# Weights and the first keys loaded as f32 by hardware DMA and cast on chip, in place of casting DMAs, on eight cores

## What was changed

The first loads are taken from the casting queue. SyncE loads the four weight matrices and the 1024 key rows of group 0 as f32 pieces of 512 KB, in order of use, into buffers that are still free: the space of two feed-forward weights, the ring, the residual tile and the space of w. ScalarE and VectorE cast each piece to bf16, among their other work. The rows of group 0 serve as its values as they are, and TensorE transposes them for z and the scores; the transposed tiles are stored to the bf16 copy in DRAM for later groups. The first 512 of these rows, still in f32, are also group 0's residual. GpSimd's list of casting DMAs starts when the last piece has been cast; it holds the other loads of before, less group 0's transposed x, the four matrices and the residual, and the rows of group 0 come behind the feed-forward weights. The second half of m goes tile by tile, and the second half of w comes behind group 0's values. Residual loads of later groups and the stores of the last group's output go from GpSimd to SyncE. The diff, cut:

```diff
-                put(ring if e < RB else acc, ring_out if e < RB else acc_out, (name, h, e),
-                    by_act if e % 2 == 0 else by_dve)
+    def product(name, h, n_ring):
+        for e in range(8):
             for j in range(4):
                 put(ring, ring_out, ("s", g, t, j), "exp")
-    setup("m", "m_act", "m_dve")
+    product("m", 0, RB)
+    product("m", 1, 8)
+    for c in range(2):
+        for j in range(4):
+            for h in range(2):
+                put(ring, ring_out, ("x0", c, j, h), "x0_act" if h == 0 else "x0_dve")
     for f in range(8):
         z(0, f)
     scores(0, range(2))
-    setup("w", "w_act", "w_dve")
+    product("w", 0, 8)
     for g in range(NG):
         if g > 0:
             scores(g, range(1, 2 * g + 2))
...
             put(ring, ring_out, ("t", g, c, j), "turn_dve" if j % 2 == 0 else "turn_act")
         for e in range(8):
             put(acc, acc_out, ("av", g, e), "ot_act" if e % 2 == 0 else "ot_dve")
+        if g == 0:
+            product("w", 1, 8)
         for j in range(4):
             for h in range(2):
                 put(ring, ring_out, ("wo", g, j, h), "x1")
...
+def load_count(n):
+    return n // SLOTS + (1 if n % SLOTS >= MADE else 0)
+def pair_pieces(a, b):
+    out = []
+    for i in range(4):
+        out += [(a, 2 * i, None), (b, 2 * i, 0), (a, 2 * i + 1, None)]
+    return out + [(b, 2 * i, 1) for i in range(4)]
+QK = pair_pieces("q", "k")
+VO = pair_pieces("v", "o")
+BY_ACT = QK[1::2] + [("x", b, None) for b in (1, 3, 5, 7)] + VO[1:12:2]
+BY_DVE = QK[0::2] + [("x", b, None) for b in (0, 2, 4, 6)] + VO[0:12:2] + VO[12:]
+CAST = {p: ("cast_act", i + 1) for i, p in enumerate(BY_ACT)}
+CAST.update({p: ("cast_dve", i + 1) for i, p in enumerate(BY_DVE)})
...
-        v1_sb = E(nc.sbuf_tensor("v1_sb", [128, 8192], BF16))
-        u2_sb = E(nc.sbuf_tensor("u2_sb", [128, 8192], BF16))
+        wf = E(nc.sbuf_tensor("wf", [128, 16384], BF16))
...
-        wo_sb = ring[:, 3 * 4096:5 * 4096]
+        wo_sb = P[:, 8192:16384]
+        v1_sb = wf[:, 0:8192]
+        u2_sb = wf[:, 8192:16384]
...
         def slot_of(key):
             n = STREAM[key]
             return n, (n % SLOTS) * 4096
+        def staged(piece):
+            what, k, h = piece
+            if what == "x":
+                src = x1 if k < 4 else wvo32
+                return src[:, (k % 4) * 1024:(k % 4 + 1) * 1024], d_x0[k], 16
+            i = QK.index(piece) if what in "qk" else 16 + VO.index(piece)
+            if 8 <= i < 16:
+                return ring32[:, (i - 8) * 1024:(i - 7) * 1024], d_rg8[i - 8], 16
+            n = 1 if i < 8 else i // 8
+            return wf32[:, (i % 8) * 1024:(i % 8 + 1) * 1024], d_wf8[i % 8], 16 * n
+        def cast_done(eng, piece):
+            by, val = CAST[piece]
+            eng.wait_ge(cast_by[by], val)
+        def halves(a, h):
+            return a.rearrange("p (k f) -> p k f", k=2)[:, :, h * 512:(h + 1) * 512]
+        def cast_to(piece):
+            what, k, h = piece
+            if what == "x":
+                return ring[:, 8192 + k * 1024:8192 + (k + 1) * 1024]
+            w = {"q": wqt, "k": wkt, "v": wvt, "o": wo_sb}[what]
+            if h is None:
+                return w[:, k * 1024:(k + 1) * 1024]
+            return halves(w[:, k * 1024:(k + 2) * 1024], h)
+        def cast_from(eng, piece):
+            what, k, h = piece
+            src, sem, val = staged(piece)
+            eng.wait_ge(sem, val)
+            if what == "x":
+                for p in QK[12:]:
+                    cast_done(eng, p)
+            if what == "o":
+                tile_full(eng, ("m", 1, 7))
+            return src if h is None else src.rearrange("p (k f) -> p k f", k=2)
         def tile_full(eng, key):
...
             g.memset(eps_s[:, :], EPS)
             g.memset(mhalf[:, :], -0.5)
             g.drain().then_inc(s_const, 1)
-            for k in range(8):
-                g.dma_start(out=wqt[:, k * 1024:(k + 1) * 1024],
-                            in_=wqt_d.ap()[k * 128:(k + 1) * 128, :]).then_inc(d_wm[k], 16)
-                g.dma_start(out=wkt[:, k * 1024:(k + 1) * 1024],
-                            in_=wkt_d.ap()[k * 128:(k + 1) * 128, :]).then_inc(d_wm[k], 16)
             def cast_xt(c):
                 g.dma_start(out=xtb.ap()[c], in_=xt_d.ap()[c]).then_inc(d_ct[c], 16)
                 g.dma_start(out=xnb.ap()[gg].rearrange("e k m -> (e k) m"),
                             in_=xn_d.ap()[gg].rearrange("e k m -> (e k) m")).then_inc(d_cn[gg], 16)
-            def load_xo(gg):
-                for j in range(4):
-                    g.dma_start(out=x1[:, j * 1024:(j + 1) * 1024],
-                                in_=xo_d.ap()[4 * gg + j]).then_inc(d_xo, 16)
-
-            cast_xt(0)
-            cast_xt(1)
             g.dma_start(out=msk[:, :], in_=msk_d.ap()[:, :]).then_inc(d_const, 16)
             g.dma_start(out=idb[:, :], in_=id_d.ap()[:, :]).then_inc(d_const, 16)
-            for k in range(8):
-                g.dma_start(out=wvt[:, k * 1024:(k + 1) * 1024],
-                            in_=wvt_d.ap()[k * 128:(k + 1) * 128, :]).then_inc(d_wv, 16)
-                g.dma_start(out=wo_sb[:, k * 1024:(k + 1) * 1024],
-                            in_=wo_d.ap()[k * 128:(k + 1) * 128, :]).then_inc(d_wv, 16)
-            cast_xn(0)
-            load_xo(0)
+            cast_done(g, BY_ACT[-1])
+            cast_done(g, BY_DVE[-1])
             cast_xt(2)
             for k in range(8):
                 g.dma_start(out=u1_sb[:, k * 256:(k + 1) * 256],
             g.dma_start(out=b2_sb[:, :], in_=b2_d.ap()[:, :]).then_inc(d_wf, 16)
             cast_xt(3)
+            cast_xn(0)
             cast_xn(1)
...
                     cast_xn(gi + 2)
                 for j in range(4):
                     rstd_of(4 + j, s_mv2, s_rs2, 4 * gi + j + 1)
-                for j in range(4):
-                    g.wait_ge(s_ln2, 4 * gi + j + 1)
-                    g.dma_start(out=out_d.ap()[4 * gi + j],
-                                in_=x1[:, j * 1024:(j + 1) * 1024]).then_inc(d_out, 16)
-                g.wait_ge(d_out, 64 * (gi + 1))
-                if gi + 1 < NG:
-                    load_xo(gi + 1)
+                if gi < NG - 1:
+                    for j in range(4):
+                        g.wait_ge(s_ln2, 4 * gi + j + 1)
+                        g.dma_start(out=out_d.ap()[4 * gi + j],
+                                    in_=x1[:, j * 1024:(j + 1) * 1024]).then_inc(d_out, 16)
         @blk.sync
         def _(s):
             def claim(key):
                 n, off = slot_of(key)
-                if n in (3, 4):
-                    s.wait_ge(s_wp, 1)
+                if n == SLOTS:
+                    for c in range(2):
+                        s.wait_ge(d_ct[c], 16)
                 if n >= SLOTS:
                     by, val = USED[n - SLOTS]
...
             def load_scores(g, t):
                 c = score_chunks(g)[t]
                 n, off = claim(("s", g, t))
-                if t < 2:
-                    s.wait_ge(d_ct[c], 16)
+                s.wait_ge(d_ct[c], 16)
                 s.dma_start(out=ring[:, off:off + 4096], in_=xtb.ap()[c]
                             ).then_inc(d_slot[n % SLOTS], 16)
...
+            for p in QK:
+                load_piece(p)
+            for b in range(8):
+                load_piece(("x", b, None))
+            for i, p in enumerate(VO):
+                cast_done(s, QK[i] if i < 8 else VO[i - 8])
+                load_piece(p)
+            for c in range(2):
+                s.wait_ge(out_of["x0_act"], 4 * (c + 1))
+                s.wait_ge(out_of["x0_dve"], 4 * (c + 1))
+                s.dma_start(out=xtb.ap()[c], in_=ring[:, c * 4096:(c + 1) * 4096]).then_inc(d_ct[c], 16)
+            s.wait_ge(out_of["m_act"], 8)
+            s.wait_ge(out_of["m_dve"], 8)
+            s.dma_start(out=mscr.ap()[:, :], in_=m_sb).then_inc(d_ms, 16)
+            for g in range(1, NG):
                 nt = 2 * g + 2
                 for t in range(nt):
                     load_scores(g, t)
-                    if g == 0 and t == 1:
-                        s.wait_ge(out_of["m_act"], 8)
-                        s.wait_ge(out_of["m_dve"], 8)
-                        s.dma_start(out=mscr.ap()[:, :], in_=m_sb).then_inc(d_ms, 16)
                     if g == NG - 1 and t == 3:
                         s.wait_ge(d_ms, 16)
                         s.wait_ge(s_acc, ACC[("av", NG - 2, 7)] + 1)
                         s.dma_start(out=m_sb, in_=mscr.ap()[:, :]).then_inc(d_ml, 16)
+                if g == 1:
+                    s.wait_ge(d_cn[0], 16)
                 s.wait_ge(d_cn[g], 16)
                 nu = n_units(g)
                 for u in range(nu):
                 for e in range(2, 8):
                     for u in range(nu):
                         load_values(g, e, u)
+                s.wait_ge(d_out, 64 * g)
+                for j in range(4):
```

(219 more changed lines are left out.)

4 lines of the change are left out of this document (removed).

## What the kernel has to compute

```python
q = jnp.einsum('bse,ek->bsk', x, Wq)
k = jnp.einsum('bse,ek->bsk', x, Wk)
v = jnp.einsum('bse,ev->bsv', x, Wv)
scores = jnp.einsum('bqk,bsk->bqs', q, k)
causal_mask = jnp.triu(jnp.ones((S, S), dtype=bool), k=1)
scores = jnp.where(causal_mask[None], -jnp.inf, scores)
attn = jax.nn.softmax(scores * Wq.shape[1] ** (-0.5), axis=-1)
out = jnp.einsum('bqs,bsv->bqv', attn, v)
x = _layernorm(x + jnp.einsum('bqv,vo->bqo', out, Wo))
P = jnp.einsum('bsd,dr->bsr', x, U1)
H = gelu(jnp.einsum('bsr,rf->bsf', P, V1) + b1)
Q = jnp.einsum('bsf,fr->bsr', H, U2)
x = _layernorm(x + jnp.einsum('bsr,rd->bsd', Q, V2) + b2)
```

## Where the time went without the edit

| | |
|---|---|
| time, median of 3 (lowest to highest) | 1736.43 us (1736.38 to 1736.98) |
| profiled execution, its time | 1735.11 us |
| profiled core's span (all cores 1728.7 to 1733.6) | 1733.6 us |
| PE busy | 1581.1 us, 91% |
| DVE, ACT, POOL busy | 638.4, 592.9, 148.8 us |
| granted TensorE clock, mean of the core | 0.971 |
| casting (software) DMA queue | 81.39 MB, 27.5% of 16 engines' span |
| hardware DMA queue | 155.20 MB, 26.5% |

### One profiled run, no edit

One profiled execution on the slowest core, in us unless ns is written; L12 is line 12 of the kernel. 1 busy time (PEld: TensorE's weight loads), 2 busy tenths in 40 slices (PEclk: granted clock), 3 DMA queues, 4 the chain that ended last, 5 costly groups with the idle time before them and its releaser, 6 DMA issues.

```text
span 1733.6 us, 25712 instructions; the slowest of 8 cores (1728.7 to 1733.6 us)
## 1 busy us (share of the span) xinstructions
PE 1581.1 (91%) x8544; PEld 772.7 (45%) x8544; DVE 638.4 (37%) x1288; ACT 592.9 (34%) x1216; POOL 148.8 (9%) x274
## 2 busy tenths in 40 slices
PE   5776299999999999999999999999999999999985
PEld 2333044444444444445444454444454444455432
DVE  0112127517236514543226450535440515361053
ACT  0210074264064405542064430264430164441023
POOL 7000001101011001100001000101000001000001
PEclk9987699999999999999999999999999999999988
DMA  9999875655574456463475525647334307424201
GB/s 135 192 155 198 147 98 170 165 91 189 176 98 147 146 195 74 127 201 113 168 98 166 175 98 177 115 98 243 134 105 166 132 25 243 147 99 163 80 1 49
DMA packets 70762, 238.23 MB, mean 137 GB/s; under 512 B 5088, under 2 KB 10352, under 8 KB 59888
## 3 DMA queue, kind: packets, MB, share of 16 engines
q0 software_dynamic: 21584, 81.39, 27.5%
q1 hardware_dynamic: 49056, 155.20, 26.5%
HBM read 264.98 MB, written 52.43 MB: 183 GB/s over the span
## 4 chain that ended last, share of the span: by engine, by line
PE 85%; issue 5%; DMA 4%; DVE 2%; ACT 2%; POOL 1%; another core or an unknown queue 1%; DVEq 1%; PEld 0%; PEldq 0%; POOLq 0%; ACTq 0%; SPq 0%
PE ps L427 26%; PE ps L455 26%; PE ps L554 6%; PE ps L546 6%; PE ps L411 6%; PE ps L506 5%; PE ps L443 3%; PE ps L535 2%; DMA xtb<-xt 2%; DMA x_ring<-xnb 2%; PE ps L576 2%; ACT p_sb L642 1%; PE ps L399 1%; DMA x_ring<-xtb 1%
## 5 line engine op out<-in xcount | busy, mean ns | idle before, releaser
L455 PE MATMUL ps<-p_sb,x_ring 128*128 128x512 bf16 (+2 forms) x2304 | 472.3, 363 | 22.4 <-DMA x_ring<-xnb 13.7
L427 PE MATMUL ps<-x_ring,zt 128*128 128x512 bf16 (+3 forms) x2304 | 464.8, 361 | 0.4 <-ACT zt L586 0.4
L455 PEld LDWEIGHTS ps<-p_sb,x_ring 128*128 128x128 bf16 x2304 | 218.2, 98 | 251.2 <-issue 28.9
L427 PEld LDWEIGHTS ps<-x_ring,zt 128*128 128x128 bf16 x2304 | 220.1, 98 | 234.9 <-issue 0.7
L596 ACT ACTIVATE p_sb<-ps,nm 128x512 bf16<-128x512 f32 (+3 forms) x288 | 187.3, 651 | 264.5 <-DVE nm L677 264.4
L677 DVE TENSOR_REDUCE nm<-ps 128x1 f32<-128x512 f32 (+3 forms) x288 | 184.5, 643 | 218.8 <-PE ps L427 218.7
L657 ACT ACTIVATE p_sb<-ps,b_sb 128x512 bf16<-128x512 f32 x256 | 171.6, 688 | 37.4 <-PE ps L546 36.3
L554 PE MATMUL ps<-p_sb,u_sb 128*128 128x512 bf16 x512 | 148.3, 379 | 9.5 <-ACT p_sb L657 9.5
L758 DVE CAST ot<-ps 128x512 bf16<-128x512 f32 x32 | 22.1, 692 | 359.7 <-PE ps L455 359.7
L411 PE MATMUL ps<-x_ring,p_sb 128*128 128x512 bf16 x512 | 118.5, 389 | 38.5 <-DVE x L763 33.5
L546 PE MATMUL ps<-p_sb,v_sb 128*128 128x512 bf16 x512 | 148.5, 379 | 0.6 <-ACT p_sb L586 0.6
(11 more groups left out here) (59 smaller groups left out, 954.5 us busy)
## 6 DMA issues: line engine op xcount, KB each, us to landing
x_ring<-xtb SPq DMA_DIRECT2D x72, 1024.0 KB, 6.4
x_ring<-xnb SPq DMA_DIRECT2D x48, 1024.0 KB, 5.4
xtb<-xt POOLq DMA_DIRECT2D x16, 1024.0 KB, 22.4
xnb<-xn POOLq DMA_DIRECT2D x8, 2048.0 KB, 36.5
x<-xo POOLq DMA_DIRECT2D x32, 512.0 KB, 8.5
out<-x POOLq DMA_DIRECT2D x32, 512.0 KB, 8.3
x_ring<-xnb SPq DMA_DIRECT2D x16, 768.0 KB, 4.9
x_ring<-xnb SPq DMA_DIRECT2D x16, 512.0 KB, 4.7
```

Of the source, the lines that this page charges most:

```text
L427: mm = t.matmul(ps[b][:, 0:w], zt[:, ec * 512 + j * 128:ec * 512 + (j + 1) * 128], ring[:, off + ec * 512:off + ec * 512 + w], start=(ec = ...
L455: mm = t.matmul(ps[b][:, q0:512], ring[:, off + k * 128:off + (k + 1) * 128], P[:, p0 + q0:p0 + 512], start=(c == 0 and k == 0), stop=(c = ...
```

## Expected

The first 210 us, where TensorE waits for data until the casting queue and GpSimd's drain end, were taken to bound the change: 17 us there and some 3 us at the last stores gave 1736 - 20 = 1716; predicted 1714 us, range 1692 to 1729.

## On the chip

The edit saved 1.1% of the run time.

| | before | after |
|---|---|---|
| time, median (lowest to highest) | 1736.41 us (1735.36 to 1736.98) | 1717.25 us (1716.9 to 1719.15) |
| profiled core's span | 1733.6 us | 1715.7 us |
| PE busy | 1581.1 us | 1573.1 us |
| DVE, ACT, POOL busy | 638.4, 592.9, 148.8 us | 656.8, 615.3, 112.2 us |
| casting queue | 81.39 MB, 27.5% | 52.02 MB, 19.6% |

The ratio is 0.9893 with a 95% interval of 0.9875 to 0.991: 19 us faster. Both medians are of four runs.

A forecast was written before the change was run, and what follows sets the result against it.

The forecast's parts named there:

- That the start ends when the casting queue ends, not when the weights come: First 210 us: GpSimd's drain in the first layer norm waits until the casting queue is empty; 17 us saved.
- The forecast had it there near 145 us: TensorE, with weights, values and residual early, reaches its layer norm near 145 us and waits longer there.
- The rival in which the drain doesn't wait for the queue, at 1672 us: First layer norm: it runs near 145 us in place of 208, time near 1672 us; no chance of its own given.
- The rival in which the f32 pieces finish near 110 us, at 1740 us: Start: pieces and casts wait for one another, drain ends at 215 us, time 1740; no chance of its own given.
- The sum: a list started at 86 us, 105 us long, ending at 191: GpSimd's remaining 22.5 MiB start behind the last cast, at the old rate; drain ends at 191 for 208, 17 us saved.
- The tail: Program's end: stores of the last output land in about 4.7 us in place of 8.3, some 3 us more saved.

## Afterwards

### Why the forecast held, and where its sum was wrong

The forecast was 1714 us (its sum gave 1716), and 1692 to 1729 as the range; the kernel took 1717.25. The main cause of the outcome is this: GpSimd's drain in the first layer norm waits until the casting DMAs have landed, and that end came 14.8 us earlier, with the power at 193.40 us in place of 208.21. With the drain replaced by a semaphore the power ran 0.33 us behind its addition, with the DMAs still under way. With the drain in place the power came 1.1 us after the last cast had landed (192.3 us). Together with the 2.1 us shorter tail this makes 17 of the 17.9 us between the two profiled spans.

**That the start ends when the casting queue ends, not when the weights come.** Right. TensorE was at the end of its possible work 40.0 us earlier than before (the last 16 matmuls before the gap begin at 133.37 us, and began at 173.38), since weights and keys came sooner. The forecast had it there near 145 us; it was at 137. It resumed only 14.8 us earlier. The other 25.2 us went into a longer wait, 58.7 us in place of 33.5. With one cast of 4 MiB moved behind the layer norm the drain ended at 173.22 us and the kernel took 1699.96; with three moved, it ended at 139.18, and the kernel took 1706.55, because TensorE then waited 38.2 us for x of group 1.

**The rival in which the drain doesn't wait for the queue, at 1672 us.** Its premise falls, and its price was wrong. With the drain taken out of the changed kernel the time was 1696.65 us, not near 1672. The power came 67 us earlier, TensorE's gap of 58.7 us was gone, and the time fell by 21. Of the 38 us that are missing, 32.7 are two new waits of TensorE, one of 29.55 us, for x of group 1. Three 1 MB loads of it, issued together, landed 43.3, 78.7 and 83.7 us later, against a median of 6.5 us over the whole kernel. Behind the drain stands a second bound, the DMA engines themselves. The drain had also held back the next casts: without it GpSimd issued the 8 MiB for group 2 at 137.8 us in place of 203.0, ahead of these loads. What they cost is not isolated by a run. The Trainium skill ("DMA: Bandwidth & Descriptors", section "SWDGE vs HWDGE vs iDMA") says that the software and the hardware queues feed different queues of each DMA engine, and that the engine goes round them in turn. The trace agrees: from 152 to 190 us of the kernel without the drain the casting queue moved 144 packets and the hardware queue 128, nearly one for one. The casts' packets were of 26 KB as written and the loads' of 8 KB, which fits the slow loads; no run changed the size of the packets, so that part is argued.

**The rival in which the f32 pieces finish near 110 us, at 1740 us.** It did not come: VectorE ended the last cast of a piece at 82.3 us.

**The sum: a list started at 86 us, 105 us long, ending at 191.** The end was 193.4, the start 82.9 and the length 110.5, so two errors of 3 and 5.5 us partly cancelled. The tail was 2.1 us for a forecast of about 3, which had been read from the landing of a load in place of a store. The total held, but the sum as a start plus a length did not describe the kernel, and that its total came within 1.3 us is in part luck. With the list started at 68.4 us the drain ended at 194.37 us, and the time was 1719.97 us, no better. The engines are busy nearly throughout: in stretches of 20 us from 20 to 180 us the mean share of all queues in the kernel after is 0.92 to 1.21. Only between 86.5 and 94.5 us does the profile show some 6 us without a packet. (Shares above 1 mean that the packets' times overlap, so prices worked out from them are rough.) What counts is then the DMA time of everything that must be moved until the last cast, more than its order. The rows of 16 engines' time by queue show it. The DMA view of the kernel before, 0 to 94 us (queue, packets, MB written, share of the engines):

```profile
q0 software_dynamic: 5010, 11.18, 85.9%
```

that of the kernel after, 0 to 68 us:

```profile
q1 hardware_dynamic: 6994, 19.41, 91.7%
```

and again the kernel after, 95 to 193 us, where about half of the bytes cast go from DRAM to DRAM:

```profile
q0 software_dynamic: 6252, 11.01, 89.0%
```

Nearly all of the casting queue's bytes are read at twice the size written. Before, its 22.4 MB read took 0.859 x 94 = 80.7 us, or 3.6 us per MB read; after, in the second stretch, 22.0 MB took 87.2 us, or 4.0. The plain f32 loads took 0.917 x 68 = 62.4 us for 19.4 MB, or 3.2 us per MB. By these estimates a weight loaded as f32 costs the DMA engines only 10 to 20% less than one cast on the way; the two read the same bytes. That fits how little 20 MiB taken from the casting queue gave.

**What made the end 14.8 us earlier.** One part is measured. The residual of group 0 is no longer read a second time, which is 2 MiB less: with that load left out of the old kernel its drain ended 6.6 us earlier and the time fell by 6.1 us. The remaining 8 us stay open between two causes. One is the cheaper f32 loads: 20 MiB are 21 MB, at an estimated 0.4 us less per MB against the old kernel's own casts, or 8 us. The other is what else the hardware queue moved up to the end of the drain, 10.1 MB before and 8.1 after (29.05 MB less the 21 of the pieces): group 0 no longer loads its keys and values into the ring, 4 MiB less, and stores its transposed keys, 2 MiB more. At 3.2 us per MB that is an estimated 6.5 us. The estimates add up to more than there is to explain, and no run isolates either.

### What to carry to other kernels

In a kernel with a backlog of casting DMAs issued by GpSimd, look at what GpSimd does next: a drain there waited for the transfers, and showed as an idle time with the releaser "issue" and no cause named. A semaphore from the addition to the power keeps the order at 0.33 us. Before taking such a drain out, ask what it holds back: here 8 MiB of casts that nothing needed yet came 65 us earlier, and TensorE waited 32.7 us for loads behind them. Where the DMA engines are busy nearly throughout, count the bytes that must move before the end of the stage; an earlier start moved nothing here, while leaving out a double read of 2 MiB gave 6.1 us and putting 4 MiB off until they were needed gave 17. Put off too much and the wait returns elsewhere: of the 54 us that 10 MiB put off gained at the drain, 11 reached the end.

### What was not expected of the hardware

- GpSimd's drain covers the casting DMAs that it issued, as long as they are under way: 67.37 us of idle time in the changed kernel, 0.33 us from addition to power for the same dependence with a semaphore. In the kernel after and in the runs with one and three casts moved the power came about 1 us after the last cast's landing, in the kernel before 2.7 us after it (205.5 and 208.21). The bars of the DMA instructions give no hint of it: the last one, for two DMAs, is 1.19 us long at 94.99 us, and the data landed near 192. The Trainium skill ("Perfetto Trace Analysis", section "DMA Instruction — SWDGE (GPSIMD)") says that such a bar ends with the making of descriptors and not with the data, and the trace agrees.
- Three 1 MB hardware loads issued together beside the backlog of casts took 43.3, 78.7 and 83.7 us to land, against a median of 6.5 us over the whole kernel. The two queues moved packets nearly one for one (144 and 128), the casts' of 26 KB as written, the loads' of 8 KB. Beside casts in packets of 2.5 KB a 1 MB load landed in 17.1 us.
- DMA time by kind at the start, as estimated above: 3.2 us per MB for plain f32 loads, 3.6 to 4.0 per MB read for casts; a 4 MiB cast from DRAM to DRAM at the end of the list held the drain for 20.2 us, 4.8 us per MB read.
